# Cross-attention with its eight steps in another order, tile 0 finished one step sooner and weights split one step sooner

## The chip, the cores and the metric

The kernel runs on one Trainium2 chip, on all 8 of its cores. Each core computes its own 4 of the 32 sequences, with the same instructions and no traffic between cores. The metric is device time in microseconds, set by the slowest core, as the median of several runs. A difference of 0.2% (0.64 us) is about what a measurement of this kernel can tell from no change.

## What is computed

One layer of a perceiver, float32: cross-attention over the sequence's own 64 tokens and 128 context tokens, then a selective scan, then self-attention, then a mixture of experts. Only the first two parts matter here.

```python
x = x + xattn(layernorm(x), ctx)     # 16 query heads in 4 groups, one key/value head per group
x = x + scan(layernorm(x))           # state-space scan, 256 channels x 16 states
x = x + ffn_block(layernorm(x))      # self-attention, then 16 experts, top 6, and a shared one

# xattn, for each of the 4 groups g:
q = rms_norm(x @ wq[g]) with rope;  k, v = x @ wk[g], x @ wv[g]
k_ctx, v_ctx = ctx @ wk_ctx[g], ctx @ wv_ctx[g]
p = softmax(q @ [k_ctx, k].T / sqrt(128) + causal mask)
out += (p @ [v_ctx, v]) @ wo[g]
```

## The kernel before

A core holds 256 tokens in two tiles of 128 (tile 0 and tile 1; a tile is two sequences). Cross-attention works in eight steps, one for each pair of a group of heads (0 to 3) and a tile. The list `XA_ORDER` sets their order; before, it is 00 10 01 11 20 30 21 31 (group, tile). Each step adds its part of the output to the tile's accumulator `xa_ACC`.

Each engine runs its own hand-written program, and engines meet at semaphores. The functions `run(s)` are the body of step s on each engine. They are pipelined: in step s, TensorE projects q, context and k/v for step s+2 (`project_q`, `project_context`, `project_kv`, all into `xa_J`), turns the probabilities of step s (`p_turn`, L790), turns q and k of step s+1 (`q_turn` L761, `k_turn` L768 and L770), multiplies by the values (`values`, L800 and L801, into `xa_PO`), forms the scores of step s+1 (L781), and last multiplies by wo into `xa_ACC`. So in steps 6 and 7 nothing is left to project, and these two steps are shorter. ScalarE takes the exponentials of step s (L432), scales them (L438), copies the turned probabilities (`xa_PT`, L458) and the output's high part (`xa_OT`, L470). VectorE does the rope, the other copy of `xa_PT` (L594), `xa_KT` (L557), the low part of `xa_OT` (L604) and the maxima (L566). The key turn of step s+1 writes the bank that the L594 copy of step s reads, so it waits for that copy.

Float32 weights come in pieces of 512 KB and are each split in two: a rounded high part by ScalarE (`Weights.round`, L110), and the rest as the low part by VectorE or GpSimd (`Weights.rest`, L115). Pieces 0 to 11 are those of cross-attention, in the order of `XA_PIECES`: q0 kv0 q1 kv1 o0 q2 kv2 o1 q3 kv3 o2 o3 (the number is the group). Pieces from 12 on belong to self-attention and wait in the same ring of 12 slots. The table `XA_SPLITS` says for each step which pieces are split in it: the first list by VectorE, in the middle of the step ahead of the L594 copy, the second by GpSimd, as the last work of the step. A projection or the product by wo waits for its piece (`w.ready`).

The scan needs a preparation of each tile (`ScanInputs`). That of tile 0, called `first`, is worked into the steps behind `TILE0_LAST`, the last step with tile 0. In step `TILE0_LAST` + 1: VectorE adds `xa_ACC` to X and takes the moments (`residual` L570, `moments` L176 to L179), GpSimd takes the root (`deviation`), VectorE normalises (L195), TensorE turns (`turn`, L200) ahead of the second product by the values, ScalarE copies (`keep`, L205), and TensorE multiplies by w_x at the end of the step (`project`, L213). In the step after it: ScalarE copies (`low_rank`, L219 and L220, ahead of the L458 copy), VectorE splits (L226 to L229), TensorE multiplies by w_dt (`expand`, L235, ahead of the first product by the values), and ScalarE takes the magnitude and the exponential (L242, L253).

SyncE loads pieces 12 to 22 one after the other; each waits until the piece in its slot was last used, which is in the step `XA_LAST` of its group.

Of the kernel before, what the change touches and what calls it, by code (L numbers as in the profile page):

```python
# [27 lines left out]
NT = TOKENS // P  # L28
# [10 lines left out]
NG, REP = 4, 4  # L39
# [229 lines left out]

XA_ORDER = [(g, t) for pair in range(0, NG, 2) for t in range(NT) for g in (pair, pair + 1)]
XA_STEPS = len(XA_ORDER)
XA_LAST = {g: max(s for s, (group, _) in enumerate(XA_ORDER) if group == g) for g in range(NG)}
TILE0_LAST = max(s for s, (_, t) in enumerate(XA_ORDER) if t == 0)

XA_SPLITS = [([4], [5]), ([6, 7], [8]), ([9], [10]), ([11], [12]), ([13], [14]), ([15], [16]), ([], [17]), ([], [])]
SA_START = [18, 19, 20, 21]
SA_SPLITS = {h: 22 + h - 1 for h in range(1, HEADS - 3)}
UNITS_AHEAD = max(SA_SPLITS.values()) + 1 - ME_FIRST  # L280
ME_SPLITS = list(range(ME_FIRST + UNITS_AHEAD, PIECES))
POOL_RESTS = {j for _, by_pool in XA_SPLITS for j in by_pool} | {*SA_START, *SA_SPLITS.values()}


def cross_attention(nc, X, xd, d, w, tables, first):
# [6 lines left out]
    with ExitStack() as ctx:  # L292
# [63 lines left out]
        def step(s):  # L356
            return XA_ORDER[s]

# [29 lines left out]
        def _(act):  # L388
# [46 lines left out]
            def normalise(s, b):  # L435
                act.wait_ge(rinv_full[b], s + 1)
                for pair in range(2):
                    done = act.activation(PR[b][:, pair, :], PR[b][:, pair, :], ACT.Copy, scale=rinv[b][:, pair:pair + 1])  # L438
                done.then_inc(pr_full[b], 1)
# [5 lines left out]
            def run(s):  # L445
# [3 lines left out]
                normalise(s, 1)  # L449
                for j in XA_SPLITS[s][0]:  # L450
                    w.round(act, j)
# [22 lines left out]
                if s == TILE0_LAST + 1:  # L474
                    first.keep(act, scan_banks[0])
                for j in XA_SPLITS[s][1]:
                    w.round(act, j)
# [22 lines left out]
        def _(dve):  # L500
# [32 lines left out]
            def project_q(s):  # L533
                bank, n = j_use["q", s]
                dve.wait_ge(J_full[bank], n + 1)
                rope(s, J[bank][:, :], 0, REP, 0).then_inc(J_dve[bank], 1)
# [42 lines left out]
            def run(s):  # L579
# [6 lines left out]
                if s + 2 < XA_STEPS:  # L586
                    project_q(s + 2)
                for j in XA_SPLITS[s][0]:
                    w.rest(dve, j)
# [65 lines left out]
        def _(pool):  # L655
# [16 lines left out]
            def norms(s):  # L672

                def roots(n, at, end):

                    pool.tensor_tensor(var[:, at:end], ss[s % 2][:, at:end, 0], eps[:, at:end], ALU.add).then_inc(var_full, 1)
                    pool.wait_ge(var_full, n + 2)
                    pool.tensor_tensor(rs[:, at:end], var[:, at:end], mhalf[:, at:end], ALU.pow).then_inc(rs_full, 1)
                    pool.wait_ge(rs_full, n + 1)

                def scaled(heads):
                    return pool.tensor_tensor(qn[s % 2][:, heads, :], t1[s % 2][:, heads, :],
                                              rs[:, heads, None].broadcast_to([P, heads.stop - heads.start, HD]), ALU.mult)

                (bank_q, n_q), (bank, n) = j_use["q", s], j_use["kv", s]
                pool.wait_ge(J_dve[bank_q], n_q + 1)
                pool.tensor_tensor(t1[s % 2][:, 0:4, :], t1[s % 2][:, 0:4, :], t2[s % 2][:, 0:4, :], ALU.add).then_inc(t_sum, 1)
                pool.wait_ge(J_act[bank_q], n_q + 1)
                roots(2 * s, 0, 4)
                pool.wait_ge(t_sum, 2 * s + 1)  # L690
                if s >= 2:
                    before = t_use["k", s - 2]
                    pool.wait_ge(T_full[before[0]], before[1] + 1)
                scaled(slice(0, 4)).then_inc(qn_full, 1)
                pool.wait_ge(rope_full, s + 1)
                pool.tensor_tensor(t1[s % 2][:, 4, :], t1[s % 2][:, 4, :], t2[s % 2][:, 4, :], ALU.add).then_inc(t_sum, 1)
                pool.wait_ge(J_act[bank], n + 1)
                roots(2 * s + 1, 4, 7)
                pool.wait_ge(t_sum, 2 * s + 2)
                scaled(slice(4, 7)).then_inc(qn_full, 1)  # L700
# [5 lines left out]
            for s in range(XA_STEPS):  # L706
# [5 lines left out]
                if s + 2 < XA_STEPS:  # L712
                    norms(s + 2)
                for j in XA_SPLITS[s][1]:
                    w.rest(pool, j)
# [1010 lines left out]
```

## Time and profile before

| | |
|---|---|
| median of 3 runs | 319.71 us (319.69 to 320.06) |
| profiled execution | 319.55 us |
| span of its slowest core (core 4) | 317.8 us; over the 8 cores 311.6 to 317.8 us |
| time around the span | 1.8 us |
| TensorE matmul busy, core 4 | 264.2 us, 83% |
| VectorE busy | 196.5 us, 62% |
| ScalarE busy | 176.2 us, 55% |
| GpSimd busy | 168.9 us, 53% |
| cross-attention, core 4 | from the start to 122.2 us; its eight steps from 33.6 to 121.5 us |

The profile is one execution of the program. All times in it are counted from the first instruction of the core. The time is that of the slowest core, and the cores are not equally fast: they run the same instructions, but their weights arrive at different times at the start and their TensorE clock, which is either full (2.4 GHz, "1.00") or half (1.2 GHz, "0.50"), is granted differently. Busy shares are averages over four stages with different limits, and say nothing on one step.

### The profile page before, as it was taken

What the parts mean: (1) busy time and instruction counts of PE and PEld (TensorE: products, weight loads), DVE (VectorE), ACT (ScalarE), POOL (GpSimd) and SP (SyncE); (2) the same over time, 40 slices, a digit from 0 to 9 for tenths busy, and PEclk for the clock granted to TensorE, in tenths of its full rate; (3) what the DMA queues carried; (4) which work ended last, traced back from release to release, by engine and by line L of the source; (5) the groups of instructions that cost most, each with busy time, mean ns of one, the idle gap of its engine ahead of it and who ended that gap; (6) DMA issues with size and microseconds to landing.
All of it is one profiled execution on the core that took longest, in us unless ns stands there. A gap on an engine that the chain in (4) does not pass through costs nothing. (4 is left out here: it accounts for less than half of the span.)

```text
span 317.8 us, 5574 instructions; the slowest of 8 cores (311.6 to 317.8 us)
## 1 busy us (share of the span) xinstructions
PE 264.2 (83%) x1922; PEld 242.4 (76%) x1922; DVE 196.5 (62%) x428; ACT 176.2 (55%) x542; POOL 168.9 (53%) x187
## 2 busy tenths in 40 slices
PE   5429897989999795857865599999999789999995
PEld 4318686878788684646654599999998689999994
DVE  3468767767767348997986444444444355677772
ACT  3253867867876486738504135565554257565631
POOL 3067776976876422545555547576553105343432
PEclk9957999999999799585559799999999999999999
DMA  6898452341143022000000020332232504654001
GB/s 163 195 331 294 74 167 75 115 148 55 66 143 122 1 68 68 0 2 0 0 0 3 0 68 1 132 119 101 99 98 86 167 0 150 184 168 150 2 0 35
DMA packets 11708, 28.98 MB, mean 91 GB/s; under 512 B 2368, under 2 KB 4672, under 8 KB 11456
## 3 DMA queue, kind: packets, MB, share of 16 engines
q1 hardware_dynamic: 10848, 26.16, 26.1%
q0 software_dynamic: 688, 2.39, 3.0%
q8 instruction: 16, 0.26, 0.4%
q14 instruction: 12, 0.10, 0.1%
q10 hardware_dynamic: 144, 0.07, 0.1%
HBM read 29.13 MB, written 0.26 MB: 93 GB/s over the span
## 5 line engine op out<-in xcount | busy, mean ns | idle before, releaser
L110 ACT ACTIVATE w_high<-w_raw 128x1024 fp32r<-128x1024 f32 (+1 forms) x53 | 49.9, 950 | 19.8 <-PEq L889 10.3
L115 POOL TENSOR_TENSOR w_low<-w_raw,w_high 128x1024 fp32r<-128x1024 f32 (+1 forms) x23 | 51.4, 2236 | 10.9 <-ACT w_high L110 10.4
L1554 POOL TENSOR_TENSOR me_HH<-me_hw,me_HH 128x256 fp32r<-128x256 f32 x25 | 22.2, 886 | 37.9 <-ACT me_HH L1456 37.7
L115 DVE TENSOR_TENSOR w_low<-w_raw,w_high 128x768 fp32r<-128x768 f32 (+1 forms) x30 | 37.7, 1258 | 6.4 <-ACT w_high L110 6.3
L126 PE MATMUL sa_J<-sa_HT,w_high 128*128 128x256 f32 x128 | 25.8, 299 | 4.5 <-DVE sa_HT L1245 4.5
L126 PE MATMUL xa_J<-w_high,xa_XT 128*128 128x512 f32 (+1 forms) x64 | 21.4, 387 | 9.2 <-ACT xa_sq L399 4.4
L126 PEld LDWEIGHTS sa_J<-sa_HT,w_high 128*128 128x128 f32 x128 | 20.4, 197 | 4.7 <-DVE sa_HT L1245 4.7
L948 ACT ACTIVATE ss_decay<-si_dt,A 128x126 f32<-128x126 f32 x64 | 19.5, 387 | 7.5 <-POOL si_dt L263 4.7
L1070 PE MATMUL ss_Y<-ident,ss_cs 128*128 128x128 f32 x64 | 17.2, 425 | 7.4 <-POOL ss_cs L1037 7.4
L1037 POOL TENSOR_TENSOR ss_cs<-ss_cy 128x256 f32<-128x256 f32 x14 | 14.4, 1030 | 16.2 <-DVE ss_cy L984 16.2
L997 DVE TENSOR_TENSOR_SCAN ss_state<-ss_decay,ss_bx 128x512 f32<-128x512 f32 x16 | 21.6, 1352 | 2.1 <-POOL ss_bx L1026 2.1
L1291 POOL TENSOR_TENSOR sa_PR<-sa_PR,sa_rinv 128x256 f32<-128x256 f32 x16 | 9.8, 615 | 24.4 <-DVE sa_rinv L1222 24.4
L126 PE MATMUL me_ACC<-w_high,me_HH 128*128 128x256 f32 x100 | 22.4, 287 | 0.2
L1070 PEld LDWEIGHTS ss_Y<-ident,ss_cs 128*128 128x128 f32 x64 | 13.5, 299 | 10.3 <-POOL ss_cs L1037 10.2
L126 PEld LDWEIGHTS xa_J<-w_high,xa_XT 128*128 128x128 f32 x64 | 12.5, 205 | 11.5 <-ACT xa_sq L399 4.6
L1456 ACT ACTIVATE me_HH<-me_hw 128x256 fp32r<-128x256 f32 x25 | 10.4, 416 | 18.8 <-DVE me_hw L1521 18.4
L399 ACT ACTIVATE xa_sq<-xa_J 128x128 f32<-128x128 f32 x56 | 14.8, 296 | 8.2 <-DVE xa_t L530 6.4
L126 PE MATMUL me_G<-me_HT,w_high 128*128 128x256 f32 x100 | 19.0, 284 | 0.4 <-issue 0.4
L1176 ACT ACTIVATE sa_PR<-sa_S,sa_nmax 128x128 f32<-128x128 f32 x32 | 11.5, 363 | 13.6 <-DVE sa_nmax L1217 13.6
L126 PE MATMUL me_U<-me_HT,w_high 128*128 128x256 f32 x100 | 18.9, 282 | 0.0
L1521 DVE TENSOR_TENSOR me_hw<-me_C,me_hu 128x256 f32<-128x256 f32 x22 | 9.3, 425 | 15.1 <-PE me_C L1583 15.0
L126 PE MATMUL sa_J<-sa_HT,w_low 128*128 128x256 f32 x64 | 18.7, 291 | 0.0
(240 smaller groups left out, 879.8 us busy)
## 6 DMA issues: line engine op xcount, KB each, us to landing
w_raw<-w_attn_dram SPq DMA_DIRECT2D x28, 512.0 KB, 4.3
w_raw<-w_moe_dram SPq DMA_DIRECT2D x25, 384.0 KB, 3.4
sel_e<-sel_e_dram POOLq DMA_DIRECT2D x1, 1408.0 KB, 6.4
sel_bc<-sel_bc_dram POOLq DMA_DIRECT2D x1, 768.0 KB, 7.5
xa_ctx_raw<-ctxT_dram SPq DMA_DIRECT2D x2, 256.0 KB, 10.1
X<-x_dram SPq DMA_DIRECT2D x2, 128.0 KB, 8.2
out_dram<-X SPq DMA_DIRECT2D x1, 256.0 KB, 2.2
w_x<-xproj_dram SPq DMA_DIRECT2D x1, 160.0 KB, 11.8
```

The source lines that it names most:

```text
L110: act.activation(self.part(HI, j), self.raw(j), ACT.Copy).then_inc(self.rounded, 1)
L115: engine.tensor_tensor(self.part(LO, j), self.raw(j), self.part(HI, j), ALU.subtract).then_inc(self.ready(j)[0], 1)
L126: last = pe.matmul(out, lhs(a), rhs(b), start=start and (a, b) == THREE[0], stop=stop and (a, b) == THREE[-1], **kw)
L399: return act.activation(sq[:, head, :], src, ACT.Square, scale=HD ** -0.5, accum_out=ss[s % 2][:, head, :])
L948: last = act.activation(decay[q % DECAY_RING][:, m, :, 1:], inputs[t].dt[:, half, :].rearrange("p (b l) -> p b l", l=LEN)[:, :, 1:], ACT.E ...
L997: dve.tensor_tensor_scan(state[q % RING][:].rearrange("p m t -> p (m t)"), decay[q % DECAY_RING][:].rearrange("p m b l -> p (m b l)"), bx[ ...
L1037: pool.tensor_tensor(cs[q % RING][:], cy[q % RING][:, 0:2, :], cy[q % RING][:, 2:4, :], ALU.add).then_inc(cs_full, 1)
L1070: mm = pe.matmul(Y[:, t, half, :], cs[q % RING][:, m, :], ident[:], start=False, stop=q % PER_HALF == PER_HALF - 1 and m == 1, skip_group_ ...
L1176: last = act.activation(PR[h % 2][:, t, :], S[h % 2][:, t * P:(t + 1) * P], ACT.Exp, bias=nmax[h % 2][:, t:t + 1], accum_out=rsum[h % 2][: ...
L1291: pool.tensor_tensor(PR[h % 2][:], PR[h % 2][:], rinv[h % 2][:, :, None].broadcast_to([P, NT, P]), ALU.mult).then_inc(pr_full, 1)
L1456: act.activation(HH[i % 2][:, HI], hw[i % 2][:], ACT.Copy).then_inc(hh_hi, 1)
L1554: pool.tensor_tensor(HH[i % 2][:, LO], hw[i % 2][:], HH[i % 2][:, HI], ALU.subtract).then_inc(hh_full, 1)
```

## The change

Two tables are written anew. All code stays as it is, but `TILE0_LAST` and `XA_LAST` are worked out from the first table: `TILE0_LAST` goes from 5 to 4, so the preparation of tile 0 for the scan goes from steps 6 and 7 to steps 5 and 6, and `XA_LAST` of group 1 goes from 3 to 5.

```diff
-XA_ORDER = [(g, t) for pair in range(0, NG, 2) for t in range(NT) for g in (pair, pair + 1)]
+XA_ORDER = [(0, 0), (1, 0), (0, 1), (2, 0), (3, 0), (1, 1), (2, 1), (3, 1)]
 XA_STEPS = len(XA_ORDER)
 XA_LAST = {g: max(s for s, (group, _) in enumerate(XA_ORDER) if group == g) for g in range(NG)}
 TILE0_LAST = max(s for s, (_, t) in enumerate(XA_ORDER) if t == 0)
 
-XA_SPLITS = [([4], [5]), ([6, 7], [8]), ([9], [10]), ([11], [12]), ([13], [14]), ([15], [16]), ([], [17]), ([], [])]
+XA_SPLITS = [([4, 5], [6]), ([7, 8], [9]), ([], [10]), ([11], [12]), ([13], [14]), ([15], [16]), ([], [17]), ([], [])]
```

The first place is VectorE's queue in step 0, from the rope of q to the copy of the keys. Before:

```order
52 L530 TENSOR_TENSOR xa_t20<-xa_J0,xa_sinw0 128x4x64
53 L115 TENSOR_TENSOR w_low<-w_raw,w_high 128x1024
54 L594 COPY xa_PT1<-xa_T1 128x512
55 L542 TENSOR_TENSOR xa_t10<-xa_J1,xa_normw1 128x256
56 L557 COPY xa_KT1<-xa_T1 128x384
```

The same place of the changed kernel:

```order
52 L530 TENSOR_TENSOR xa_t20<-xa_J0,xa_sinw0 128x4x64
53 L115 TENSOR_TENSOR w_low<-w_raw,w_high 128x1024 x2
54 L594 COPY xa_PT1<-xa_T1 128x512
55 L542 TENSOR_TENSOR xa_t10<-xa_J1,xa_normw1 128x256
56 L557 COPY xa_KT1<-xa_T1 128x384
```

Two pieces are split ahead of the L594 copy in place of one. In step 1 the count stays at two (pieces 7 and 8 for 6 and 7), and in step 2 VectorE splits none; in each of steps 0, 1 and 2 GpSimd still splits one piece, which is now 6, 9, 10 in place of 5, 8, 10.

The second place is TensorE's queue from the end of step 5 (the last product by wo) into step 6. Before:

```order
323 L126 MATMUL xa_ACC<-w_high,xa_OT 128x256 x4
324 L790 MATMUL xa_T<-ident,xa_PR 128x128 x8
325 L761 MATMUL xa_T<-ident,xa_qn 128x128 x4
326 L800 MATMUL xa_PO<-xa_PT,xa_VC 128x256
327 L801 MATMUL xa_PO<-xa_PT,xa_VS 128x256
328 L768 MATMUL xa_T<-ident,xa_qn 128x128 x2
329 L770 MATMUL xa_T<-ident,xa_qn 128x2x64
330 L200 MATMUL xa_J<-ident,si_xn 128x128 x2
331 L800 MATMUL xa_PO<-xa_PT,xa_VC 128x256
```

And of the changed kernel:

```order
324 L126 MATMUL xa_ACC<-w_high,xa_OT 128x256 x4
325 L213 MATMUL xa_J<-si_XF,w_x 128x128 x2
326 L213 MATMUL xa_J<-si_XF,w_x 32x128 x2
327 L790 MATMUL xa_T<-ident,xa_PR 128x128 x8
328 L761 MATMUL xa_T<-ident,xa_qn 128x128 x4
329 L235 MATMUL xa_J<-si_DL,w_dt 128x128 x2
330 L800 MATMUL xa_PO<-xa_PT,xa_VC 128x256
331 L801 MATMUL xa_PO<-xa_PT,xa_VS 128x256
332 L768 MATMUL xa_T<-ident,xa_qn 128x128 x2
```

The product by w_x (L213) now stands between steps 5 and 6, that by w_dt (L235) in step 6, and the turn L200 has left step 6 for step 5. Between steps 6 and 7, where the product by w_x stood, nothing stands now.

The third place is ScalarE's queue at the end of the exponentials of step 6. Before:

```order
78 L438 ACTIVATE xa_PR<-xa_PR,xa_rinv 128x192 x4
79 L458 ACTIVATE xa_PT<-xa_T 128x512
80 L424 ACTIVATE xa_QT<-xa_T 128x4x2x64
81 L470 ACTIVATE xa_OT<-xa_PO 128x2x4x64
82 L205 ACTIVATE si_XF<-xa_J 128x256
```

And of the changed kernel:

```order
78 L438 ACTIVATE xa_PR<-xa_PR,xa_rinv 128x192 x4
79 L219 ACTIVATE si_DL<-xa_J 128x128
80 L220 ACTIVATE si_BC<-xa_J 32x128
81 L458 ACTIVATE xa_PT<-xa_T 128x512
82 L424 ACTIVATE xa_QT<-xa_T 128x4x2x64
83 L242 ACTIVATE si_az<-xa_J,dt_bias 128x128 x2
84 L253 ACTIVATE si_ez<-si_az 128x256
```

Two small copies of the scan's preparation now stand ahead of the L458 copy in step 6, and no longer in step 7.

## Rows read from the trace of the kernel before

**Rows 1.** Spans of cores 2 and 4, with the mean granted TensorE clock.

```profile
core 2: 315.6 us, clock 0.918
...
core 4: 317.8 us, clock 0.914
```

**Rows 2.** Timeline, core 4, TensorE, steps 0 to 3: start us, us, instruction.

```profile
33.63 0.50 PE L126 MATMUL xa_J<-w_high,xa_XT 128*128 128x512 f32 x1 [0.93 <-DVE xa_XT L519]
...
44.99 0.39 PE L126 MATMUL xa_J<-w_high,xa_XT 128*128 128x512 f32 x1
...
57.95 0.39 PE L126 MATMUL xa_J<-w_high,xa_XT 128*128 128x512 f32 x1
...
60.04 0.36 PE L126 MATMUL xa_J<-w_high,xa_CT 128*128 128x256 f32 x1
...
69.76 0.39 PE L126 MATMUL xa_J<-w_high,xa_XT 128*128 128x512 f32 x1
```

**Rows 3.** Timeline, core 4, TensorE: keys turned in steps 0, 1, 2; idle before, releaser.

```profile
39.89 0.41 PE L768 MATMUL xa_T<-ident,xa_qn 128*128 128x128 f32 x2 [0.61 <-DVE xa_PT L594]
...
52.84 0.41 PE L768 MATMUL xa_T<-ident,xa_qn 128*128 128x128 f32 x2 [1.52 <-DVE xa_PT L594]
...
64.66 0.41 PE L768 MATMUL xa_T<-ident,xa_qn 128*128 128x128 f32 x2 [1.22 <-DVE xa_PT L594]
```

**Rows 4.** Timeline, core 4, VectorE: weight splits of steps 0, 1, 2.

```profile
37.08 2.06 DVE L115 TENSOR_TENSOR w_low<-w_raw,w_high 128x1024 fp32r<-128x1024 f32 x1 [0.41 <-ACT w_high L110]
...
48.30 3.80 DVE L115 TENSOR_TENSOR w_low<-w_raw,w_high 128x1024 fp32r<-128x1024 f32 x2 [0.38 <-ACT w_high L110]
...
61.24 2.67 DVE L115 TENSOR_TENSOR w_low<-w_raw,w_high 128x1024 fp32r<-128x1024 f32 x1 [0.36 <-ACT w_high L110]
```

**Rows 5.** Windows, core 4, step 6: length, busy by engine (count), granted clock, DMA.

```profile
103.66:114.37 10.71, 9.07 (x51) 8.06 (x52) 4.70 (x13) 6.49 (x20) 4.73 (x5) 0.84 0.01 2
```

**Rows 6.** Windows, core 2, step 6: the same columns.

```profile
100.84:109.87 9.03, 7.39 (x52) 6.69 (x52) 4.71 (x13) 6.48 (x20) 4.72 (x5) 1.00 0.02 5
```

**Rows 7.** Timeline, core 4, TensorE, steps 5 and 6.

```profile
98.74 0.60 PE L800 MATMUL xa_PO<-xa_PT,xa_VC 128*128 128x256 f32 x2
...
105.17 1.34 PE L790 MATMUL xa_T<-ident,xa_PR 128*128 128x128 f32 x8 [1.51 <-ACT xa_PR L438]
```

**Rows 8.** Windows, core 4, ahead of step 0's splits: granted clock, DMA share, GB/s last.

```profile
32.00:36.00 4.00, 2.89 (x17) 2.04 (x17) 2.38 (x7) 3.27 (x14) 3.07 (x6) 1.00 0.07 15
```

**Rows 9.** Timeline, core 4, GpSimd: the split that ends step 1.

```profile
58.53 2.40 POOL L115 TENSOR_TENSOR w_low<-w_raw,w_high 128x1024 fp32r<-128x1024 f32 x1
```

**Rows 10.** Timeline, core 4, VectorE, step 6.

```profile
104.55 0.40 DVE L570 TENSOR_TENSOR X<-xa_ACC,X 128x256 f32<-128x256 f32 x1
...
105.46 0.18 DVE L179 BATCH_NORM_AGGREGATE si_mv<-si_stats 128x2 f32<-128x6 f32 x1
...
107.26 0.41 DVE L195 TENSOR_SCALAR si_xn<-X,si_mv,si_rstd 128x256 f32<-128x256 f32 x1
```

**Rows 11.** Timeline, core 4, VectorE, step 5.

```profile
93.80 0.69 DVE L527 TENSOR_TENSOR xa_t<-xa_J,xa_cosw 128x512 f32<-128x512 f32 x1 [0.43 <-PE xa_J L126]
...
95.52 2.12 DVE L115 TENSOR_TENSOR w_low<-w_raw,w_high 128x1024 fp32r<-128x1024 f32 x1 [0.37 <-ACT w_high L110]
...
98.17 0.41 DVE L542 TENSOR_TENSOR xa_t<-xa_J,xa_normw 128x256 f32<-128x256 f32 x1
```

**Rows 12.** Timeline, core 2, TensorE, steps 6 and 7.

```profile
105.46 0.38 PE L200 MATMUL xa_J<-ident,si_xn 128*128 128x128 f32 x2
...
109.71 1.16 PE L213 MATMUL xa_J<-si_XF,w_x 128*128 128x128 f32 x8
...
112.20 0.61 PE L235 MATMUL xa_J<-si_DL,w_dt 128*128 128x128 f32 x4
```

**Rows 13.** Timeline, core 2, ScalarE, step 7.

```profile
111.54 0.27 ACT L219 ACTIVATE si_DL<-xa_J 128x128 f32<-128x128 f32 x1
...
111.85 0.57 ACT L458 ACTIVATE xa_PT<-xa_T 128x512 f32<-128x512 f32 x1
```

## The prediction

> **What bounds the kernel now.** I read the spans of the cores first, since the slowest core is the time. Core 4 sets it with 317.8 us, and core 2 ends 2.2 us before it [rows 1]. The chain that ended last lies wholly in the mixture of experts and tells nothing of the stage that is changed, so I read that stage from the timeline of core 4, engine by engine.
>
> TensorE begins steps 0, 1, 2 and 3 of cross-attention at 33.63, 44.99, 57.95 and 69.76 us [rows 2]. So step 0 takes 11.36 us, step 1 12.96 and step 2 11.81. What makes step 1 the longest stands in TensorE's waits: in each step the turn of the keys waits for VectorE's copy L594, for 0.61, 1.52 and 1.22 us in steps 0, 1 and 2 [rows 3]. VectorE is late there because its weight splits stand ahead of that copy: one of 2.06 us in step 0, two of 3.80 us together in step 1, one of 2.67 us in step 2 [rows 4]. From the key turn on the order of TensorE is a chain (values, k/v projection, scores, maxima, exponentials of the next step), so whatever VectorE splits ahead of the copy lengthens the step by nearly its own length.
>
> Step 6 is short, but on core 4 it takes 10.71 us at a mean granted clock of 0.84, and on core 2 9.03 us at 1.00 [rows 5, 6]. On core 4 TensorE had waited 1.51 us for the exponentials at the step's start [rows 7]; behind this wait its clock fell to half for a while. So 1.68 us of core 4's time are the clock's.
>
> **Step 0: a second split on VectorE.** The pair in step 1 takes 3.80 us where the single one of step 0 takes 2.06, so it adds 3.80 - 2.06 = 1.74 us ahead of a copy that TensorE already waits for. The steps themselves say 12.96 - 11.36 = 1.60 us. Bounds 1.6 and 1.74; I take 1.74, since the row of the pair is the same work at the same place. The piece is there: DMA is at 0.07 of its capacity from 32 us on [rows 8], because the 12 first loads have landed. ScalarE's second rounding is hidden behind VectorE's first split. GpSimd's norms run beside it.
>
> The Trainium skill (SBUF — State Buffer, "SBUF: two separate sides") says that a VectorE instruction with two inputs in SBUF and a GpSimd one that reads SBUF can't share their port, and that the later one waits to the end of the other. The pair of 3.80 us ran beside such GpSimd work in step 1 and shows 1.9 us for each split. By the rule at its hardest a whole GpSimd instruction would be added, up to the 2.40 us of its longest one there, and core 4's sum would be about +3.1 us; by the row nothing is added, and the sum, +0.67 us, goes by the row.
>
> **Step 1: nothing.** VectorE splits two pieces as before. TensorE's context projection now needs the piece that GpSimd splits at the end of the step before. In step 2 of before the same two instructions stand so: GpSimd's split runs from 58.53 to 60.93 [rows 9], the context projection starts at 60.04 [rows 2], so it would wait 0.89 us. In step 1 that is covered by the 1.52 us for which TensorE waits at the key turn anyway; without that cover it would cost the 0.89.
>
> **Step 2: a split less on VectorE.** The 2.67 us go, and with them the wait of 1.22 us at the key turn. But the context projection of this step (for group 3) needs piece 9, which GpSimd has only at 60.93 us in the time of before, and that is the 0.89 us of above, now uncovered. Saved: 1.22 - 0.89 = 0.33 us. The bounds are 0.3 and, if TensorE didn't wait for the piece, 1.2. I take 0.33.
>
> Steps 3 and 4 have the same work as before on every engine; the small products for the skip diagonals move from step 4 to step 3, behind the maxima in both. SyncE's loads: piece 14 waits for step 5's q projection, two steps later, and piece 19 for the end of step 5; pieces 20 and 21 queue behind it. Piece 14 is rounded at the end of step 4, over a step after its load can start, and 18 to 21 only in self-attention, so I cost these at nothing. GpSimd's own DMAs stand where they stood.
>
> **Step 5: the scan's first half enters a full step.** VectorE's residual and moments run from 104.55 to 105.64 in step 6 [rows 10], 1.09 us. In step 5 they stand between the reciprocals and the rope, where VectorE waits 0.43 us for TensorE and 0.37 us for ScalarE's rounding [rows 11]. 1.09 - 0.80 = 0.29 us come through to the copy L594. Then the normalisation (0.41 us [rows 10]) stands behind `project_context` (98.17 to 98.58 [rows 11]), and TensorE's turn of it, ahead of the second product by the values. Normalised at 98.58 + 0.29 + 0.41 = 99.28, turned (0.38 us on core 2 [rows 12], of which about 0.25 come before the next can start) at about 99.5, where the product by the values stood at 98.74 [rows 7]. So the step is 0.8 us longer. The bounds: 0.3 if only the delay on VectorE counts, 1.2 if GpSimd's root is late too. I take 0.8.
>
> **Step 6: a smaller wait, and other work of the scan.** The product by w_x (1.16 us [rows 12]) now stands in the wait of 1.51 us at the step's start, and leaves 0.35 us of it. In the step, low_rank delays the copy L458, the turn of q behind it and so the whole of TensorE by 111.85 - 111.54 = 0.31 us [rows 13], the product by w_dt adds 0.61 us and the turn that has left takes 0.38 away [rows 12]: +0.54 us. Bounds 0.2 (the copies find room) and 0.9 (the turn's wait was nothing). With a wait of 0.35 us where 1.51 stood, I expect no fall of the clock here: on core 4 this gives 1.68 us back, on core 2, which did not lose it, nothing.
>
> **Step 7: less of the scan.** The 0.31 us of copies go, and the product by w_dt ahead of the values (0.61 us [rows 12], partly over the end of the turns). These two are side by side; 0.31 and 0.61 are the bounds, I take 0.4. What stays behind the last output (logarithm, step sizes, residual) is unchanged, and so are the scan itself and all behind it.
>
> **The sum.** Core 4: 1.74 - 0.33 + 0.8 + 0.54 - 1.68 - 0.4 = +0.67 us, from 317.8 to 318.5 us. Core 2: the same without the clock's 1.68, +2.35 us, from 315.6 to 317.9 us. The profiled execution took 319.55 us, 1.8 more than its span, and the median is 0.16 above it. On core 4 alone the time would be 320.2 us. But with the fall gone the cores stand nearly level, and which core has the latest start and which a lost clock elsewhere is drawn anew in each execution; a run whose slowest core had lost nothing in step 6 would gain 2.35, 321.9 us. Between 320.2 and 321.9, nearer to the first because it is the measured slowest core, I forecast 320.7 us.
>
> **The rivals.**
> 1. The clock falls in step 7 instead. The product by w_x has also left the wait between steps 6 and 7, where nothing stands now. The exponentials are ready no sooner there, so a wait about as long as that product, 1.16 us [rows 12], followed by turns alone, arises just ahead of the last products. Against it: on core 2 a wait as long as core 4's in step 6 left the clock at 1.00 [rows 6]. If it falls, the price is that of step 6, 1.68 us, on top of core 4's 320.2: 321.9 us. The Trainium skill (TensorE: Matmul & The Clock Gate, "Part 4: PE-mode transpose") says that transposes don't count as work of TensorE in the way that products do, which would make the wait worse than its length. By this rule, the behaviour of core 4 in step 6, a wait and then eight turns, is what would be seen; core 2, with the same instructions, contradicts it only if nothing else bears on it.
> 2. No core that decides had lost its clock in step 6, so the change is worth its structural +2.35 us: 321.9 us. For it: the clocks differ between cores in one execution. Against it: the slowest core of the profile did lose it.
> 3. Faster: the scan's work in steps 5 and 6 is absorbed by waits. Then 0.8 and 0.54 us go from core 4's sum, which becomes -0.67 us: 318.9 us. It decides when the two together cost under 0.1 us. For it: VectorE has waits in step 5, and step 6 had 1.51 us of idle TensorE. Against it: in step 5 the normalisation stands in a queue directly ahead of what TensorE needs next.
> 4. Same: only half of the two is absorbed, or step 2 saves its whole 1.2 us: near 319.6 us.
>
> **How the numbers follow.** My forecast 0.55, of which 0.2 lies within 0.2% of before (319.07 to 320.35 us); rival 1 0.13, rival 2 0.15, rival 3 0.10, rival 4 0.07. So faster 0.10, same 0.27, slower 0.63. The likeliest case has 319.9 to 321.4 us for itself. The range takes in rivals 1 and 2 with a little of their own spread and leaves out rival 3 and the far end of the costs: 319.3 to 322.1 us.
>
> **What would show each step.** After the change, step 0 should take about 13.0 us and step 1 still about 13.0, with key-turn waits of about 1.5 us in both; step 2 about 11.5 us with a wait of 0.9 us of the context projection for GpSimd's `w_low`; steps 3 and 4 11.2 us; step 5 about 12.1 us; step 6 9.6 us on every core with the clock at 1.00; step 7 6.7 us. I am wrong if step 2 falls to 10.6 us, if step 5 stays at 11.3, if the granted clock falls behind step 6 or 7, or if the scan's stage or self-attention change their lengths.

## The result, and the profile after it

The changed kernel took 320.3 us (median of 20 runs, 318.9 to 323.2), the kernel before 319.1 us on the same chip. The ratio is 1.0045, with a 95% interval of 1.0025 to 1.0065: slower by 1.4 us (0.8 to 2.1). Ratios are taken over runs timed in turn, without those in which half of the chip ran at a lower clock throughout, so they differ a little from the ratio of two medians (here 1.2 us apart). The sign and the size are those of the forecast. The steps behind it are not all so: the cost of steps 0 and 5 was sized too large, and so was the gain of the clock, and these misses partly cancelled.

Spans of the changed kernel's cores, of which the slowest is now core 0:

```profile
core 0: 319.4 us, clock 0.908
...
core 4: 318.2 us, clock 0.914
```

The same core as in [rows 2] and [rows 5], core 4, step by step. Each row is a stretch, its length, the busy time of TensorE, its weight loads, VectorE, ScalarE and GpSimd with the number of instructions, the granted clock, and the DMA. Steps 0 to 2 run from the first product of one step to that of the next, as in [rows 2], steps 3 to 7 between the ends of the products by wo, as in [rows 5]. The last row is self-attention.

```profile
33.17:45.68 12.51, 10.78 (x72) 9.42 (x72) 9.05 (x18) 9.85 (x35) 7.17 (x10) 1.00 0.60 149
45.68:58.66 12.98, 10.70 (x74) 9.37 (x72) 9.65 (x18) 9.71 (x35) 9.71 (x11) 1.00 0.04 7
58.66:70.12 11.46, 10.45 (x74) 9.39 (x72) 5.92 (x16) 8.21 (x33) 8.75 (x11) 1.00 0.36 126
70.28:81.52 11.24, 10.46 (x72) 9.34 (x72) 8.30 (x20) 8.76 (x33) 8.58 (x10) 1.00 0.30 94
81.52:92.79 11.27, 10.47 (x72) 9.35 (x72) 7.96 (x18) 8.76 (x33) 8.67 (x10) 1.00 0.40 141
92.79:104.29 11.50, 10.65 (x75) 9.50 (x75) 8.11 (x23) 9.03 (x34) 9.46 (x12) 1.00 0.01 1
104.29:113.74 9.45, 8.69 (x59) 7.25 (x58) 4.25 (x11) 7.39 (x24) 4.36 (x3) 1.00 0.47 168
113.74:120.59 6.85, 4.98 (x28) 3.77 (x28) 2.57 (x7) 3.32 (x10) 0.79 (x1) 1.00 0.23 78
168.27:249.96 81.69, 75.03 (x600) 73.49 (x600) 37.18 (x99) 39.04 (x114) 46.18 (x38) 0.94 0.22 74
```

And of the kernel before, core 4, the stretches that its rows ahead of the prediction don't give: steps 5 and 7, and self-attention.

```profile
92.38:103.66 11.28, 10.46 (x72) 9.14 (x70) 7.96 (x17) 8.76 (x33) 8.69 (x10) 1.00 0.37 123
...
114.37:121.47 7.10, 6.15 (x41) 4.79 (x39) 3.41 (x10) 4.61 (x15) 1.12 (x1) 1.00 0.23 75
...
169.13:249.49 80.36, 72.80 (x600) 71.21 (x600) 37.13 (x99) 39.16 (x114) 46.16 (x38) 0.98 0.23 76
```

| step | before | predicted | after |
|---|---|---|---|
| 0 | 11.36 | 13.1 (+1.74) | 12.51 (+1.15) |
| 1 | 12.96 | 12.96 (0) | 12.98 |
| 2 | 11.81 | 11.48 (-0.33) | 11.46 (-0.35) |
| 3, 4 | 11.24, 11.22 | the same | 11.24, 11.27 |
| 5 | 11.28 | 12.1 (+0.8) | 11.50 (+0.22) |
| 6 | 9.03 (10.71 where the clock fell) | 9.6 (+0.54) | 9.45 (+0.42) |
| 7 | 7.10 | 6.7 (-0.4) | 6.85 (-0.25) |

With the clock at 1.00 the eight steps cost 1.15 + 0.02 - 0.35 + 0.05 + 0.22 + 0.42 - 0.25 = +1.26 us, where the prediction had +2.35 for such a core. Step 2 differs between cores: 11.46 to 11.68 us over the eight, the longest on core 0. On core 4 the clock's 1.68 us came back, and cross-attention without its start is 0.42 us shorter than before. That core ends 0.4 us later all the same, because self-attention took 81.69 us at a clock of 0.94 in place of 80.36 at 0.98. That is not the change: self-attention takes 80.2 to 82.7 us over the cores of the kernel before and 80.3 to 82.7 over those of the changed one, and its mean over the cores of one profile lies between 80.9 and 81.8 us in all ten profiles, with the old order and the new. The scan between the two (47.65 to 47.70 us on every core) and the experts behind them (68.2 to 68.5) keep their lengths.

The waits of TensorE in the changed kernel, core 4, over the eight steps (the kernel before has [rows 3] and [rows 7] in their place):

```profile
38.16 0.63 PE L761 MATMUL xa_T<-ident,xa_qn 128*128 128x128 f32 x4 [0.65 <-ACT xa_PT L458]
...
40.58 0.41 PE L768 MATMUL xa_T<-ident,xa_qn 128*128 128x128 f32 x2 [0.92 <-DVE xa_PT L594]
...
48.91 0.36 PE L126 MATMUL xa_J<-w_high,xa_CT 128*128 128x256 f32 x1 [0.89 <-POOL w_low L115]
...
53.55 0.41 PE L768 MATMUL xa_T<-ident,xa_qn 128*128 128x128 f32 x2 [1.25 <-DVE xa_PT L594]
...
61.87 0.35 PE L126 MATMUL xa_J<-w_high,xa_CT 128*128 128x256 f32 x1 [0.88 <-POOL w_low L115]
...
99.12 0.41 PE L200 MATMUL xa_J<-ident,si_xn 128*128 128x128 f32 x2 [0.71 <-DVE si_xn L195]
...
104.13 1.16 PE L213 MATMUL xa_J<-si_XF,w_x 128*128 128x128 f32 x8
105.80 1.34 PE L790 MATMUL xa_T<-ident,xa_PR 128*128 128x128 f32 x8 [0.51 <-ACT xa_PR L438]
107.35 0.63 PE L761 MATMUL xa_T<-ident,xa_qn 128*128 128x128 f32 x4 [0.21 <-ACT xa_PT L458]
...
114.80 1.34 PE L790 MATMUL xa_T<-ident,xa_PR 128*128 128x128 f32 x8 [1.07 <-ACT xa_PR L438]
```

Steps 1 and 2 are as the prediction drew them: the context projection waits 0.89 and 0.88 us for GpSimd's piece; in step 1 the turns of q and of the keys would have waited anyway (0.65 and 1.52 us before, nothing and 1.25 now), and in step 2 that wait is what is left of the gain. In step 0 the key turn waits 0.92 us where 1.5 was expected. Step 6 opens with 0.51 us of idle TensorE behind the product by w_x, and the clock stays at 1.00; step 7 opens with 1.07 us, and it stays too. Both hold for all eight cores.

Why step 0 missed stands in VectorE's splits. VectorE, changed kernel, core 4, steps 0 and 1:

```profile
36.62 3.21 DVE L115 TENSOR_TENSOR w_low<-w_raw,w_high 128x1024 fp32r<-128x1024 f32 x2 [0.39 <-ACT w_high L110]
...
48.98 3.82 DVE L115 TENSOR_TENSOR w_low<-w_raw,w_high 128x1024 fp32r<-128x1024 f32 x2 [0.37 <-ACT w_high L110]
```

and GpSimd's rope sum L687 beside them, same core:

```profile
36.33 1.28 POOL L687 TENSOR_TENSOR xa_t<-xa_t 128x512 f32<-128x512 f32 x1 [1.73 <-DVE xa_t L530]
...
49.26 1.31 POOL L687 TENSOR_TENSOR xa_t<-xa_t 128x512 f32<-128x512 f32 x1
```

The sum needs the last piece of the rope, which VectorE gives just ahead of its split. The split then waits 0.39 us for ScalarE's rounding, and in this gap the sum starts: 36.33 to 37.61 us. The same picture in the kernel before, step 3, GpSimd and then VectorE of core 4:

```profile
72.77 1.29 POOL L687 TENSOR_TENSOR xa_t<-xa_t 128x512 f32<-128x512 f32 x1
```

```profile
73.07 2.07 DVE L115 TENSOR_TENSOR w_low<-w_raw,w_high 128x1024 fp32r<-128x1024 f32 x1 [0.38 <-ACT w_high L110]
```

The sum ends at 74.06, the split 1.08 us later. So 2.07 us is not the length of a split. The theory that the runs had to test: **a split takes some 1.2 us, and GpSimd's sum, which starts in the gap ahead of it, holds it up for the rest.** Then the second split of step 0 adds one undisturbed split, 1.15 us, and not the difference of two rows that were each held up in their own way.

### The profile page after: what moved, and what is told of

It is laid out like the page before. It is cut to its first block and busy times, and to the rows that moved or that the text cites. A ratio compares the mean times of both kernels' runs of the same rounds, so it can differ in the third digit from the quotient of the medians.

```text
span 319.4 us, 5574 instructions; the slowest of 8 cores (313.0 to 319.4 us)
## 1 busy us (share of the span) xinstructions
PE 266.6 (83%) x1922; PEld 244.5 (77%) x1922; DVE 194.1 (61%) x428; ACT 176.0 (55%) x542; POOL 168.1 (53%) x187
## 5 line engine op out<-in xcount | busy, mean ns | idle before, releaser
L115 DVE TENSOR_TENSOR w_low<-w_raw,w_high 128x768 fp32r<-128x768 f32 (+1 forms) x30 | 35.3, 1182 | 4.2 <-ACT w_high L110 4.2
L126 PEld LDWEIGHTS xa_J<-w_high,xa_XT 128*128 128x128 f32 x64 | 12.5, 205 | 11.2 <-ACT xa_sq L399 4.8
L1456 ACT ACTIVATE me_HH<-me_hw 128x256 fp32r<-128x256 f32 x25 | 10.4, 416 | 18.8 <-DVE me_hw L1521 18.4
L1176 ACT ACTIVATE sa_PR<-sa_S,sa_nmax 128x128 f32<-128x128 f32 x32 | 11.5, 363 | 14.9 <-DVE sa_nmax L1217 14.9
L687 POOL TENSOR_TENSOR xa_t<-xa_t 128x512 f32<-128x512 f32 x8 | 11.3, 1412 | 14.7 <-DVE xa_t L530 14.7
## 6 DMA issues: line engine op xcount, KB each, us to landing
xa_ctx_raw<-ctxT_dram SPq DMA_DIRECT2D x2, 256.0 KB, 10.7
```

Source lines behind the costliest of these rows:

```text
L115: engine.tensor_tensor(self.part(LO, j), self.raw(j), self.part(HI, j), ALU.subtract).then_inc(self.ready(j)[0], 1)
L126: last = pe.matmul(out, lhs(a), rhs(b), start=start and (a, b) == THREE[0], stop=stop and (a, b) == THREE[-1], **kw)
L1176: last = act.activation(PR[h % 2][:, t, :], S[h % 2][:, t * P:(t + 1) * P], ACT.Exp, bias=nmax[h % 2][:, t:t + 1], accum_out=rsum[h % 2][: ...
L1456: act.activation(HH[i % 2][:, HI], hw[i % 2][:], ACT.Copy).then_inc(hh_hi, 1)
```

## The experiments

Each ratio is against the kernel before, timed in turn on the same chip (318.87 us beside the first four, 318.68 us beside the other four, on another chip). So kernels of the two groups are compared by their ratios.

**1. The new splits alone.** The order of the steps is the old one.

```diff
-XA_SPLITS = [([4], [5]), ([6, 7], [8]), ([9], [10]), ([11], [12]), ...
+XA_SPLITS = [([4, 5], [6]), ([7, 8], [9]), ([], [10]), ([11], [12]), ...
```

> The order of before with the new table of splits (pieces 4 and 5 in step 0, none on VectorE in step 2), so the scan's preparation stays in steps 6 and 7 and no projection waits for GpSimd. Theory A (the terms of the forecast): step 0 is 1.7 us longer than before (13.0 us, like step 1), step 1 stays at 12.95, step 2 falls from 11.81 to about 10.6 us since nothing holds up the key turn, steps 5, 6 and 7 stay at 11.3, 9.0 (10.7 where the clock falls) and 7.1 us; total +0.5 us. Rival: GpSimd's splits are late in this order too, then step 2 stays at 11.5 us and the total is +1.4 us.

318.22 us, ratio 0.9992 (0.9968 to 1.0016): no difference, and less than the +0.5 us expected. Step 2 of core 4:

```profile
57.45:67.79 10.34, 10.21 (x72) 9.37 (x72) 6.01 (x16) 8.01 (x32) 8.72 (x11) 1.00 0.40 140
```

Step 0 costs less than the 1.7 us expected, as in the changed kernel, and in the old order step 2 falls to 10.34 us: the split that left VectorE is worth 11.81 - 10.34 = 1.47 us, which pays for step 0. In the new order the same step takes 11.46. So the order takes 1.1 us back in step 2, through the wait for piece 9.

**2. The scan's preparation left where it was**, in steps 6 and 7, with the new order and the new splits.

```diff
-TILE0_LAST = max(s for s, (_, t) in enumerate(XA_ORDER) if t == 0)
+TILE0_LAST = max(s for s, (_, t) in enumerate(XA_ORDER) if t == 0) + 1
```

> The changed kernel with the scan's preparation of tile 0 put back into steps 6 and 7 (TILE0_LAST one higher). Theory A: steps 0 to 4 are those of the changed kernel, step 5 goes from 11.49 back to 11.26 us, step 6 from 9.44 to 9.03 us on cores whose clock stays at 1.00 and to 10.7 us on those where it falls behind the wait of 1.5 us, step 7 from 6.85 to 7.1 us. So cores without the fall are 0.4 us faster than in the changed kernel, cores with it 1.3 us slower, and the time is equal to the changed kernel's or up to 0.7 us over it. Rival (the move of the preparation is what costs): the time falls by its price, 0.8 us or more, to near that of before.

319.91 us, ratio 1.0037 (1.0017 to 1.0056), not told apart from the changed kernel. So the loss is made in steps 0 to 2, by order and splits together. Moving the preparation costs 0.22 + 0.42 - 0.25 = 0.4 us where no clock is lost, and saves the clock's fall on the cores that have one: here cores 2 and 5 take 10.70 and 10.63 us for step 6, in the changed kernel none does.

**3. The root behind GpSimd's sum in step 5**, to see whether the 1.22 us of VectorE's split there hang on which of the two starts first.

```diff
 (norms, behind the sum L687)
+                if s == TILE0_LAST + 3:
+                    first.deviation(pool)
 (GpSimd's loop)
-                if s == TILE0_LAST + 1:
-                    first.deviation(pool)
```

> The changed kernel with GpSimd's two small root instructions (deviation, step 5) moved behind its sum of the rope parts (L687), so that this sum starts as early in step 5 as in other steps. Port theory: VectorE's weight split of step 5, which took 1.22 us in the changed kernel where 2.1 us stood in other steps, took 1.22 only because the sum started behind it; now the sum starts first, the split is back at about 2.1 us, and step 5 is 0.7 to 0.8 us longer, near 12.2 us (11.49 in the changed kernel). Rival (the short split has another cause, such as its data or its place): the split stays at 1.2 us and step 5 at 11.5 us.

320.23 us, ratio 1.0069 (1.0043 to 1.0096). Step 5 takes 12.01 us. VectorE of core 4 in it:

```profile
92.80 1.22 DVE L115 TENSOR_TENSOR w_low<-w_raw,w_high 128x1024 fp32r<-128x1024 f32 x1
...
95.97 0.41 DVE L195 TENSOR_SCALAR si_xn<-X,si_mv,si_rstd 128x256 f32<-128x256 f32 x1 [0.44 <-POOL si_rstd L191]
```

and GpSimd:

```profile
92.96 2.19 POOL L687 TENSOR_TENSOR xa_t<-xa_t 128x512 f32<-128x512 f32 x1 [0.47 <-DVE xa_t L530]
```

The length of the step does not prove the theory here, since it came by another way: the split stayed at 1.22 us and it was the sum that was held up, 2.19 us for 1.29, and the root and the normalisation with it. But the pair of rows shows the same exclusion from the other side. The split starts 0.16 us before the sum and has its full speed; the sum ends 1.13 us after the split.

**4. The sum waits for the split**, in the kernel before. Nothing is removed or made smaller; one wait is added.

```diff
                 pool.wait_ge(J_dve[bank_q], n_q + 1)
+                if s >= 2 and XA_SPLITS[s - 2][0]:
+                    pool.wait_ge(*w.ready(XA_SPLITS[s - 2][0][-1]))
                 pool.tensor_tensor(t1[s % 2][:, 0:4, :], t1[s % 2][:, 0:4, :], t2[s % 2][:, 0:4, :], ALU.add).then_inc(t_sum, 1)
```

> The kernel before, with one wait more on GpSimd in each of steps 0 to 5: its sum of the rope parts (L687) waits until VectorE's weight splits of the step are done. Port theory: each split on VectorE falls from about 2.07 to 1.1 us (the pair of step 1 from 3.80 to about 2.3), the key turn's wait goes, and steps 2 to 5 fall from 11.8, 11.2, 11.2, 11.3 to about 10.5 us each, step 0 and step 1 by 0.7 to 1.5 us; total 4 to 5 us faster, near 315 us. Rival (a split of 1024 columns takes 2 us whatever GpSimd does): nothing on VectorE changes, GpSimd's norms come 1 us later into the time that they have to spare, and the time stays within 0.5 us of before.

313.14 us, ratio 0.9829 (0.9805 to 0.9853): 5.5 us faster than the kernel before, a little more than expected. VectorE's splits in steps 0, 1 and 2, core 4 (this core began earlier):

```profile
32.63 1.23 DVE L115 TENSOR_TENSOR w_low<-w_raw,w_high 128x1024 fp32r<-128x1024 f32 x1 [0.41 <-ACT w_high L110]
...
43.05 2.36 DVE L115 TENSOR_TENSOR w_low<-w_raw,w_high 128x1024 fp32r<-128x1024 f32 x2 [0.37 <-ACT w_high L110]
...
54.55 1.23 DVE L115 TENSOR_TENSOR w_low<-w_raw,w_high 128x1024 fp32r<-128x1024 f32 x1 [0.35 <-ACT w_high L110]
```

GpSimd's sum, which has become line 689, behind the third of them:

```profile
55.93 1.26 POOL L689 TENSOR_TENSOR xa_t<-xa_t 128x512 f32<-128x512 f32 x1 [1.12 <-DVE w_low L115]
```

and steps 1, 2 and 3:

```profile
39.91:51.43 11.52, 10.60 (x72) 9.28 (x72) 8.29 (x19) 9.70 (x34) 8.73 (x11) 1.00 0.36 122
51.43:61.79 10.36, 10.23 (x72) 9.28 (x72) 7.05 (x17) 8.73 (x33) 8.71 (x11) 1.00 0.41 142
61.79:72.16 10.37, 10.23 (x72) 9.28 (x72) 7.06 (x17) 8.74 (x33) 8.13 (x10) 1.00 0.16 53
```

1.23, 2.36 and 1.23 us stand where [rows 4] has 2.06, 3.80 and 2.67. So the splits were held up for 0.83, 1.44 and 1.44 us. Steps 1 and 2 are shorter by just that (1.44 and 1.45 us), and step 3, whose split took 2.07 us, by 0.87. Step 0 is shorter by 0.63 us, as TensorE had waited for only 0.61 us there [rows 3]. The sum itself keeps its 1.26 us, and nothing that counts waits for it. The theory is shown: the same instructions on the same engines, in another order of start. The ends of the rows say that it is exclusion and not sharing: in the kernel before, each single split (steps 0 and 2 to 5) ends 1.08 or 1.09 us after the sum, while the sum keeps its 1.28 or 1.29 us.

**5. The new order alone**, with the old table of splits.

```diff
-XA_ORDER = [(g, t) for pair in range(0, NG, 2) for t in range(NT) for g in (pair, pair + 1)]
+XA_ORDER = [(0, 0), (1, 0), (0, 1), (2, 0), (3, 0), (1, 1), (2, 1), (3, 1)]
```

> The new order of the steps with the old table of splits. Theory: the order itself costs, since groups come sooner and their weights are split too late: step 1 projects q of group 2, whose piece 5 GpSimd splits as its last work of step 0, and step 2 projects from piece 8, GpSimd's last of step 1. Step 0 back at 11.2 to 11.3 us (one split on VectorE), step 1 longer than 12.96 us by the wait for piece 5 (0.5 to 2.5 us), step 2 at 11.5 to 13.5 us. Over all 319.5 to 323 us, slower than the kernel before. Rival, that the early splits cost what the order does not: step 0 short, steps 1 and 2 not above 13.0 and 11.8 us, and the time 0.5 to 1.5 us under that of the changed kernel.

330.29 us, ratio 1.0352 (1.0331 to 1.0373): 11.2 us slower, far outside what was expected. Steps 1 and 2 of core 4:

```profile
44.30:62.88 18.58, 13.75 (x71) 11.95 (x71) 9.28 (x19) 10.05 (x34) 10.57 (x11) 0.82 0.02 5
62.88:80.27 17.39, 12.14 (x72) 11.27 (x73) 7.05 (x18) 9.18 (x33) 9.58 (x11) 0.90 0.23 83
```

and TensorE's waits in them:

```profile
47.21 0.62 PE L126 MATMUL xa_J<-w_high,xa_XT 128*128 128x512 f32 x1 [2.91 <-POOL w_low L115]
...
52.74 0.36 PE L126 MATMUL xa_J<-w_high,xa_CT 128*128 128x256 f32 x1 [1.93 <-DVE w_low L115]
...
65.78 0.47 PE L126 MATMUL xa_J<-w_high,xa_XT 128*128 128x512 f32 x1 [2.91 <-POOL w_low L115]
...
70.19 0.36 PE L126 MATMUL xa_J<-w_high,xa_CT 128*128 128x256 f32 x1 [2.34 <-DVE w_low L115]
```

The projection of q waits for GpSimd, the split that would follow waits for the rope of that q, and the context projection waits for that split: two waits in a row where the expectation had one, and the granted clock at 0.82 and 0.90 on top. So the order needs the earlier splits, and the two tables can't be judged apart: the new splits alone are free, the new order alone costs 11.2 us, both together 1.4.

**6. The changed kernel with the wait of experiment 4.**

> The changed kernel, with one wait added: GpSimd's rope sum (L687 of the changed kernel) waits until VectorE has done its splits of the step, in steps 0 to 5. Theory (the two engines shut each other out of SBUF, and the sum that starts in VectorE's 0.37 us wait for the high part holds up the split): splits of 1.2 to 1.25 us a piece, step 1 at 11.5 us in place of 12.96, steps 3 and 4 at 10.4 us in place of 11.25, step 5 at 10.4 to 11.2 us, and step 2 still bound by GpSimd's piece 9 for the context projection, 10.4 to 11.5 us. In all 5 to 6 us off the changed kernel: 314 to 315.5 us, and 1 to 2 us above the kernel before with the same wait (313.1 us). Rival, that the gain of the wait belongs to the old order: under 2 us off.

315.98 us, ratio 0.9913 (0.9892 to 0.9934), so 2.8 us faster than the kernel before, and about 4.2 us faster than the changed kernel, where 5 to 6 was expected. Core 4, steps 1, 2 and 5:

```profile
44.14:55.66 11.52, 10.49 (x72) 9.38 (x72) 8.29 (x18) 9.68 (x34) 8.71 (x11) 1.00 0.04 8
55.66:67.19 11.53, 10.50 (x73) 9.45 (x72) 5.93 (x16) 8.21 (x32) 8.75 (x11) 1.00 0.36 125
...
87.94:99.44 11.50, 10.66 (x75) 9.49 (x75) 8.12 (x23) 9.03 (x34) 8.88 (x12) 1.00 0.01 1
```

Step 2 gains nothing from the wait, since it has no split on VectorE and is bound by GpSimd's piece 9, and step 5 gains nothing, since its split was already undisturbed; that is where the expectation (10.4 to 11.2 us for step 5) missed. In experiment 4 both take 10.4 us, and step 0 takes 10.73 us where it takes 11.83 here. So with the collision gone the change costs about 2.7 us (the ratios 0.9913 and 0.9829, give or take 1 us), more than the 1.4 us that it cost with it.

**7. TensorE kept at work in the wait of step 6**, kernel before.

```diff
+                if s == TILE0_LAST + 1:
+                    refill(pe, j_use["scan1"], J_act, J_dve)
+                    keep_warm(pe, J[j_use["scan1"][0]], ident, 6)
```

> The kernel before, with six products of no use (128x512 out of ident into a free bank) ahead of the turn of the probabilities in step 6, where TensorE waits 1.5 us. Theory (on the cores that lost their clock in step 6 it was lost because TensorE stood still there): no granted clock under full in step 6 on any core, step 6 at 9.03 us on all eight in place of 10.7 on two, the slowest core 1 to 1.7 us sooner when it is such a core, the median 0 to 1.5 us under the kernel before. Rival (the fall is set by something else, or it only moves): a core still at 10.7 us in step 6, or a fall in steps 7 or the scan that gives the time back.

318.15 us, ratio 0.9985 (0.9969 to 1.0001), which is not told apart from no change. The products on TensorE and then step 6, core 4:

```profile
101.54 1.50 PE L134 MATMUL xa_J<-ident 128*128 128x128 f32 x12
...
101.70:110.73 9.03, 8.73 (x64) 7.83 (x63) 4.70 (x13) 6.48 (x20) 4.73 (x5) 1.00 0.00 0
```

The six products are 128 columns wide each, and not 512 as the expectation has it; they show as 12 rows and fill the wait. All 8 cores take 9.02 to 9.04 us for step 6 at full clock, and none falls in step 7. Without the products, in the profiles of the kernel before and of experiments 1, 2 and 4, 9 of 32 cores take 10.6 to 10.7. In the time this gives some 0.5 us (0 to 1.0), less than the 1.68 us of one core; the slowest core of a run is not always one that lost it.

**8. Both edits, 4 and 7, in the kernel before**: the version that the experiments point to.

> The kernel before with both edits: GpSimd's sum behind VectorE's splits, and the six products in the wait of step 6. Steps 1 to 5 at 11.5 and 4 times 10.4 us as with the first edit alone, step 6 at 9.03 us on every core. If both gains add, 311.6 to 313.1 us; if the clock's fall only moves elsewhere, 313.1 us as with the first edit alone.

312.03 us, ratio 0.9782 (0.9763 to 0.9800): 6.9 us faster than the kernel before, and the fastest of all that were run. Steps 1 to 5 take 11.5 and four times 10.4 us, step 6 9.02 to 9.04 on all 8 cores, as expected.

## Why the prediction came out as it did

**Step 0, the largest term, was mis-sized**: +1.74 predicted, +1.15 measured. The second split was priced as the difference of two rows, 3.80 - 2.06, "the same work at the same place". It was not, and the prediction's "GpSimd's norms run beside it" is where the reason lies, since the sum is the first of them: the pair of step 1 is held up for 1.44 us, the single one of step 0 for 0.83 (experiment 4), so that difference holds 0.6 us of a hold-up that step 0 does not have. The bounds, 1.6 and 1.74, rested on the same two stretches and were far too narrow. ScalarE's second rounding was called hidden; it made the turn of q wait 0.65 us, but the key turn behind it still waited 0.92, so it cost nothing. And [rows 8] show DMA for 32 to 36 us only; over the whole of step 0 its share was 0.60 in the changed kernel. The split still waited for nothing but the rounding.

The Trainium skill's rule on the shared port (SBUF — State Buffer, "SBUF: two separate sides") was weighed as something that might be added to the rows. It was inside them. The prediction said that the pair "shows 1.9 us for each split" and that the row adds nothing. The runs show 1.18 us for each and a hold-up of 1.44. By that rule, the one that starts first keeps the port for its whole length, and the other waits to its end. The rows of steps 0 (the sum runs from 36.77 to 38.05 us) and 3 and of experiment 3 agree within 0.15 us: by start and end VectorE would wait 0.97 and 0.99 us and GpSimd 1.06, and they were held for 0.83, 0.85 and 0.93. Steps 1 and 2 of the kernel before agree in who ends last, but not in who started first (below).

**Step 1** (0 predicted, +0.02) **and step 2** (-0.33 predicted, -0.35 on core 4 and -0.13 on core 0, which is now the slowest) held, with the projection's waits at the places and of the length named (0.89 and 0.88 us).

**Step 5 was mis-sized**: +0.8 predicted, +0.22 measured. VectorE, changed kernel, core 4, step 5:

```profile
93.67 0.41 DVE L570 TENSOR_TENSOR X<-xa_ACC,X 128x256 f32<-128x256 f32 x1
...
95.92 1.22 DVE L115 TENSOR_TENSOR w_low<-w_raw,w_high 128x1024 fp32r<-128x1024 f32 x1
...
98.57 0.41 DVE L195 TENSOR_SCALAR si_xn<-X,si_mv,si_rstd 128x256 f32<-128x256 f32 x1
```

and GpSimd:

```profile
93.20 2.41 POOL L115 TENSOR_TENSOR w_low<-w_raw,w_high 128x1024 fp32r<-128x1024 f32 x1
...
96.35 1.92 POOL L687 TENSOR_TENSOR xa_t<-xa_t 128x512 f32<-128x512 f32 x1
```

The residual and the moments delay the rope, so the rounding is ready when the rope ends; the split starts at once, ahead of the sum, and takes 1.22 us in place of the 2.12 of [rows 11]. The step of the prediction that failed is the 2.12 us, taken as fixed. What the preparation adds on VectorE comes back as a hold-up that is gone. TensorE's turn (L200) waits 0.71 us, as expected in kind. With the hold-up gone in all steps (experiment 6 against 4) the preparation in step 5 costs 11.50 - 10.38 = 1.1 us.

**Steps 6 and 7** were right in kind and a little large: +0.54 for +0.42, and -0.4 for -0.25. No core lost its clock in step 6 of the changed kernel, as predicted, and none in step 7 either: the wait there is 1.07 us, and rival 1 did not happen.

**The clock's 1.68 us** on core 4 came back, but as a term of the time it was too large: experiment 7 takes the fall away alone and gains 0.5 us, with an interval that reaches down to nothing. The forecast of 320.7 us stood 1.15 us above the 319.55 us that it started from, so it held 2.35 us of structure less 1.2 us for the clock. Measured, it is 1.26 us of structure less about 0.5, so 0.8 us, against 1.4 (0.8 to 2.1) in the timing; the rest is not accounted for. That the forecast came so near is luck: a structural sum 1.1 us too large met a gain taken about 0.7 us too large. Rival 3 (the scan's work absorbed, faster) was half right in its mechanism: step 5 nearly absorbed it; step 0 is what kept the sign.

What stays open: why the sum wins in steps 1 and 2 of the kernel before although its row begins 0.29 us after the split's (61.53 against 61.24 in [rows 4]). GpSimd, kernel before, core 4, step 2:

```profile
60.87 0.64 POOL L709 DMA_DIRECT2D sel_e<-sel_e_dram  x1
61.53 1.29 POOL L687 TENSOR_TENSOR xa_t<-xa_t 128x512 f32<-128x512 f32 x1
```

A DMA issue of GpSimd stands directly ahead of the sum there, and not in steps 0, 3 and 5; in experiment 4 such an issue ran beside a split and did not slow it. This was not tried apart, and the profile's start times on GpSimd are rough.

## What to carry to other kernels

A row's duration is what the instruction took where it stood, not what it costs. Before pricing an added instruction by a neighbour, look for a second, shorter duration of the same form, and at what the other engine does in the excess; if there is one, the order of start is worth an experiment of its own, and here one wait on an engine with time to spare gained 5.5 us. And a cost that shows on the slowest core of one profile (a lost clock) counts in the median only as often as such a core decides.

## What the runs showed of the hardware

- A VectorE tensor_tensor of 128x1024 with both inputs in SBUF takes 1.22 to 1.23 us alone and 2.06 to 2.12 us when a GpSimd tensor_tensor of 128x512 (1.26 to 1.31 us alone) starts some 0.3 us ahead of it. The other way round the GpSimd one takes 1.92 us (changed kernel, step 5) or 2.19 us (experiment 3) and the split keeps its 1.22.
- VectorE's rope (two inputs, one of them from PSUM) ran beside GpSimd's split of 2.40 us in steps 1 to 5 of the kernel before with its rows at 0.69 and 0.41 us, as in step 0, where no such split ran beside it.
- A wait of 1.51 us of TensorE, with turns behind it, cost the clock on some cores and not on others in one execution (9 of 32 cores over four profiles: half clock behind the turns, 10.6 to 10.7 us for the step in place of 9.03); with products in the wait on none of 16 (experiments 7 and 8), and behind a wait of 1.07 us with the same turns on none of the 8 of the changed kernel.
